# Compacting only the key word, with the rows of factors left in place and a looked-up order

### Which function is being tuned?

```python
def step(mat, t):                       # one of 200000 steps
    i, j, theta = t
    c = jnp.cos(theta); s = jnp.sin(theta)
    ri = mat[i]; rj = mat[j]
    mat = mat.at[i].set(c * ri - s * rj)   # indices past the last row are dropped
    mat = mat.at[j].set(s * ri + c * rj)
    return (mat, None)
mat, _ = jax.lax.scan(step, jnp.eye(256), (idx_i, idx_j, rots))
...
x = x + layernorm(x) @ mat.T + mix(layernorm(x))
x = x + ffn(layernorm(x))
```

### Which lines change?

The passes move only the key word, in which each word carries the distance that it has to go. The two factor arrays stay where they are. The rows of five numbers are laid by ScalarE and VectorE in four slots before the passes, in their first places, and stored while the passes run. After the passes the distance is taken out of the key word, the word's own number is added, and this order (125 x 3200 integers) is stored as a second array. In the rotation's loop GpSimd first gathers the entry of the order, one turn ahead, and then the row that it names; the index is computed one turn earlier. One of the two terms of R, a row scaled by a factor per partition, moves from GpSimd to ScalarE, after levels 1 and 2. In the preparation the first `tile()` stands behind the reduction of the angles, and the pieces are spread over more slots (the base at slot 17 in place of 10); the passes end at slot 46 as before.

```diff
+        self.order = nc.dram_tensor("write_order", (SEG * self.W, 1), I32, kind="Internal").ap()
...
+                def looked_up(turn, b):
                     g.wait_ge(s_ix, turn + 1); g.sem_inc(s_go, 1)
                     for x in X2:
-                        g.indirect_dma_start(out=got[:, x, :], out_offset=None, in_=wr.rows, in_offset=bass.IndirectOffsetOnAxis(ap=idx[:, x:x + 1], axis=0),
+                        g.indirect_dma_start(out=row[b][:, x:x + 1], out_offset=None, in_=wr.order, in_offset=bass.IndirectOffsetOnAxis(ap=idx[:, x:x + 1], axis=0),
+                                             bounds_check=SEG * wr.W - 1, oob_is_err=False).then_inc(s_row[x], 16)
+
+                def fetched(turn, b):
+                    for x in X2:
+                        g.wait_ge(s_row[x], turn * 16 + 16); g.sem_inc(s_go, 1)
+                        g.indirect_dma_start(out=got[:, x, :], out_offset=None, in_=wr.rows, in_offset=bass.IndirectOffsetOnAxis(ap=row[b][:, x:x + 1], axis=0),
                                              bounds_check=SEG * wr.W - 1, oob_is_err=False).then_inc(s_got[x], 16)
-                g.wait_ge(s_ln, 4)
-                fetched(0)
+                g.wait_ge(s_ln, 6)
+                looked_up(0, 0)
+                fetched(0, 0)
+                looked_up(1, 1)
                 g.memset(M[:, :, :], 0.0).then_inc(s_c, 1)
                 g.wait_ge(s_c, 2)
                 for k in range(2):
                     g.tensor_copy(M[:, k, k * P:(k + 1) * P], ident[:, :]).then_inc(s_c, 1)
-                fetched(1)
+                looked_up(2, 0)
+                fetched(1, 1)
...
                 def body(i, b):
-                    fetched(i + 2)
+                    g.wait_ge(s_ix, i + 4); g.sem_inc(s_go, 1)
+                    fetched(i + 2, b)
+                    looked_up(i + 3, 1 - b)
                     g.wait_ge(s_setup, i * 2 + 2); g.sem_inc(s_go, 1)
                     g.wait_ge(s_wts, i + 1); g.sem_inc(s_go, 1)
                     for x in X2:
                         g.tensor_scalar(r2[:, :], rowk[:, :], nxt[b][:, x, 1:2], nxt[b][:, x, 3:4], ALU.is_equal, ALU.mult).then_inc(s_gc, 1)
-                        g.wait_ge(s_own, i * 2 + (x + 1)); g.sem_inc(s_go, 1)
-                        g.tensor_scalar(r1[:, :], own[b][x][:, :], nxt[b][:, x, 4:5], None, ALU.mult).then_inc(s_gc, 1)
-                        g.wait_ge(s_gc, i * 4 + (2 * x + 2)); g.sem_inc(s_go, 1)
-                        g.tensor_tensor(RR[x][:, :], r1[:, :], r2[:, :], ALU.add).then_inc(s_R, 1)
+                        g.wait_ge(s_r1, i * 2 + (x + 1)); g.sem_inc(s_go, 1)
+                        g.wait_ge(s_gc, i * 2 + (x + 1)); g.sem_inc(s_go, 1)
+                        g.tensor_tensor(RR[x][:, :], r1[x][:, :], r2[:, :], ALU.add).then_inc(s_R, 1)
                         g.wait_ge(s_R, i * 2 + (x + 2)); g.sem_inc(s_go, 1)
...
+                def own_term(x, i, b):
+                    a.wait_ge(s_own, i * 2 + (x + 1))
+                    a.wait_ge(s_setup, i * 2 + 2)
+                    a.wait_ge(s_R, i * 2 + 1)
+                    a.activation(r1[x][:, :], own[b][x][:, :], ACT.Copy, scale=nxt[b][:, x, 4:5]).then_inc(s_r1, 1)
...
+                        if 1 <= k <= 2:
+                            own_term(k - 1, i, b)
...
+                    if not first:
+                        for x in X2:
+                            v.wait_ge(s_row[x], turn * 16)
...
+                indices(1, 1)
                 decoded(0, 0)
-                indices(1)
+                indices(2, 0)
...
-                indices(2)
+                indices(3, 1)
...
-                    indices(i + 3)
+                    indices(i + 4, b)
...
-BASE_SLOT, LAST_SLOT = 10, 46
+BASE_SLOT, LAID_SLOT, LAST_SLOT = 17, 19, 46
...
+                sp.wait_ge(ordered, 1)
+                sp.dma_start(wr.order.rearrange("(p w) c -> p (w c)", w=W), last_word).then_inc(so, 16)
+                sp.wait_ge(so, 32)
...
+                    if s == LAID_SLOT + 8:
+                        g.wait_ge(laid, 4)
+                        g.sem_inc(s_go, 1)
+                        g.iota(own[:, :].bitcast(I32), pattern=[[1, W]], base=0, channel_multiplier=W).then_inc(rowi, 1)
...
-                v.wait_ge(s_w, 32)
-                tile()
...
+                v.wait_ge(s_w, 32)
+                tile()
...
-                bit = scr[:, :].bitcast(I32)
-                v.scalar_tensor_tensor(ki[:, :], runs, 0.0, keep, ALU.max, ALU.mult)
+                bit, key = scr[:, :].bitcast(I32), kf[:, :].bitcast(I32)
+                assert at[0] == LAID_SLOT, at[0]
+                v.tensor_scalar(key, runs, 0.0, None, ALU.max)
                 link(v.tensor_copy(bit, slot))
-                link(v.tensor_scalar(bit, bit, 18, 1 << 30, ALU.logical_shift_left, ALU.bitwise_or))
-                link(v.tensor_tensor(ki[:, :], ki[:, :], bit, ALU.bitwise_or))
-                tile()
+                link(v.tensor_scalar(ki[:, :], bit, 18, 1 << 30, ALU.logical_shift_left, ALU.bitwise_or))
+                v.engine_nop().then_inc(formed, 1)
+                v.tensor_scalar(bit, key, D - 1, None, ALU.bitwise_and).then_inc(nums, 1)
+                tile()
+                second, third = own[:, :].bitcast(I32), joins[:, :].bitcast(I32)
+                v.wait_ge(laid, 1)
+                v.tensor_scalar(second, key, 8, D - 1, ALU.logical_shift_right, ALU.bitwise_and).then_inc(nums, 1)
+                tile()
+                v.wait_ge(laid, 2)
+                link(v.tensor_scalar(third, key, 16, 1, ALU.logical_shift_right, ALU.bitwise_and))
+                v.scalar_tensor_tensor(words[:, 0:W - 1, 2], third[:, 1:W], 0.25, third[:, 0:W - 1], ALU.mult, ALU.add).then_inc(nums, 1)
+                v.tensor_copy(words[:, W - 1:W, 2], third[:, W - 1:W]).then_inc(nums, 1)
+                tile()
+                v.wait_ge(laid, 3)
 
                 for b in range(BITS):
                     s = 1 << b
@@ -851,20 +899,12 @@
                     link(v.tensor_scalar(bit, now, 1 << (18 + b), None, ALU.bitwise_and))
                     link(v.scalar_tensor_tensor(then.bitcast(F32), bit, 0.0, now.bitcast(F32), ALU.is_equal, ALU.mult))
                     tile()
-                    v.copy_predicated(then[:, 0:W - s], bit[:, s:W], now[:, s:W])
-                    if b < BITS - 3:
-                        tile()
-                    v.copy_predicated(own[:, 0:W - s], bit[:, s:W], own[:, s:W])
-                    link(v.copy_predicated(joins[:, 0:W - s], bit[:, s:W], joins[:, s:W]))
+                    link(v.copy_predicated(then[:, 0:W - s], bit[:, s:W], now[:, s:W]))
                     tile()
-                v.engine_nop().then_inc(comp, 1)
                 assert at[0] == LAST_SLOT, at[0]
-                last_key, free = ((ki[:, :], kf[:, :].bitcast(I32)), (kf[:, :].bitcast(I32), ki[:, :]))[BITS % 2]
-                v.tensor_scalar(free, last_key, D - 1, None, ALU.bitwise_and).then_inc(nums, 1)
-                v.tensor_scalar(bit, last_key, 8, D - 1, ALU.logical_shift_right, ALU.bitwise_and).then_inc(nums, 1)
-                link(v.tensor_scalar(last_key, last_key, 16, 1, ALU.logical_shift_right, ALU.bitwise_and))
-                v.scalar_tensor_tensor(words[:, 0:W - 1, 2], last_key[:, 1:W], 0.25, last_key[:, 0:W - 1], ALU.mult, ALU.add).then_inc(nums, 1)
-                v.tensor_copy(words[:, W - 1:W, 2], last_key[:, W - 1:W]).then_inc(nums, 1)
+                link(v.tensor_scalar(last_word, last_word, 18, (1 << BITS) - 1, ALU.logical_shift_right, ALU.bitwise_and))
+                v.wait_ge(rowi, 1)
+                v.tensor_tensor(last_word, last_word, own[:, :].bitcast(I32), ALU.add).then_inc(ordered, 1)
...
-                    if s == LAST_SLOT:
-                        a.wait_ge(comp, 1)
+                    if s == LAID_SLOT:
+                        a.wait_ge(formed, 1)
                         a.activation(words[:, :, 3], own[:, :], ACT.Copy).then_inc(laid, 1)
+                    if s == LAID_SLOT + 1:
                         a.activation(words[:, :, 4], joins[:, :], ACT.Copy).then_inc(laid, 1)
-                        free = (kf[:, :].bitcast(I32), ki[:, :])[BITS % 2]
-                        for k, field in enumerate((free, scr[:, :].bitcast(I32))):
+                    for k, field in enumerate((scr, own)):
+                        if s == LAID_SLOT + 2 + k:
                             a.wait_ge(nums, k + 1)
-                            a.activation(words[:, :, k], field, ACT.Copy, scale=float(D)).then_inc(laid, 1)
+                            a.activation(words[:, :, k], field[:, :].bitcast(I32), ACT.Copy, scale=float(D)).then_inc(laid, 1)
```

More of the change, by code:

```diff
@@ L90, in rotation_matrix @@
         X2 = range(2)
-        number = sb("number", [P, 2]); past = sb("past", [P, 2]); inside = sb("inside", [P, 2]); begun = sb("begun", [P, 2, SEG]); shift = sb("shift", [P, 2])
-        at = sb("at", [P, 2]); idx = sb("idx", [P, 2], I32); got = sb("got", [P, 2, WORDS])
```

(45 more changed lines are left out.)

### What did one profiled run look like?

One profiled execution on the slowest core, in us unless ns is written; L12 is line 12 of the kernel. 1 busy time (PEld: TensorE's weight loads), 2 busy tenths in 40 slices (PEclk: granted clock), 3 DMA queues, 4 the chain that ended last, 5 costly groups with the idle time before them and its releaser, 6 DMA issues. The chain is left out here.

```text
span 2323.5 us, 41475 instructions
## 1 busy us (share of the span) xinstructions
PE 1998.3 (86%) x13758; PEld 1329.7 (57%) x13758; DVE 1496.9 (64%) x3637; ACT 1130.3 (49%) x2943; POOL 745.7 (32%) x815
## 2 busy tenths in 40 slices
PE   1768888875289999999997999999999199999997
PEld 0222333332179999999996455555555166666665
DVE  5898888883178888888886455556564224444333
ACT  1545666657256666666663555555554022222221
POOL 1101111110067676767674000303030333323321
PEclk8888999998789999999998999999999599999998
DMA  2000000001130000000001011212120322223200
GB/s 86 25 21 23 28 27 28 30 21 67 79 140 0 0 0 0 0 0 0 0 0 38 26 54 54 72 52 74 54 78 28 94 96 86 79 96 102 93 26 7
DMA packets 69318, 103.90 MB, mean 45 GB/s; under 512 B 15559, under 2 KB 58252, under 8 KB 68438
## 3 DMA queue, kind: packets, MB, share of 16 engines
q1 hardware_dynamic: 48531, 71.97, 9.4%
q0 software_dynamic: 20672, 30.38, 4.6%
HBM read 57.48 MB, written 49.98 MB: 46 GB/s over the span
## 5 line engine op out<-in xcount | busy, mean ns | idle before, releaser
L994 ACT ACTIVATE st_F<-st_ps_s 125x512 f32<-125x512 f32 x400 | 206.6, 603 | 129.0 <-PE st_ps_s L932 129.0
L1348 ACT ACTIVATE at_F<-at_ps_s 128x500 f32<-128x500 f32 x400 | 202.9, 600 | 127.0 <-PE at_ps_s L1206 127.0
L1691 PE MATMUL ex_y<-ex_w,ex_hT 128*128 128x256 f32 (+1 forms) x1024 | 227.5, 380 | 0.0
L1681 PE MATMUL ex_h<-ex_XT,ex_w 128*128 128x465 f32 (+1 forms) x512 | 213.3, 577 | 1.7 <-DMA ex_w<-in_w 1.7
L1691 PEld LDWEIGHTS ex_y<-ex_w,ex_hT 128*128 128x128 f32 (+1 forms) x1024 | 187.4, 185 | 32.5 <-issue 3.2
L1767 DVE TENSOR_TENSOR ex_yo<-ex_y,ex_b 128x256 f32<-128x256 f32 x64 | 27.2, 424 | 267.0 <-PE ex_y L1691 266.2
L1714 ACT ACTIVATE ex_hT<-ex_h,ex_b 128x465 f32<-128x465 f32 (+1 forms) x128 | 85.6, 669 | 177.5 <-PE ex_h L1681 177.5
L321 ACT ACTIVATE ST<-pss 128x128 f32<-128x128 f32 (+3 forms) x644 | 167.6, 260 | 5.1
L201 PE MATMUL pq<-QP 128*128 128x128 f32 (+1 forms) x1104 | 167.5, 274 | 0.0
L1681 PEld LDWEIGHTS ex_h<-ex_XT,ex_w 128*128 128x128 f32 x512 | 98.0, 192 | 113.2 <-issue 109.2
L201 PEld LDWEIGHTS pq<-QP 128*128 128x128 f32 x1104 | 153.3, 192 | 5.0
(11 more groups left out here) (361 smaller groups left out, 4813.6 us busy)
## 6 DMA issues: line engine op xcount, KB each, us to landing
ex_w<-in_w SPq DMA_DIRECT2D x16, 1024.0 KB, 9.5
write_rows<-st_big SPq DMA_DIRECT2D x1, 7812.5 KB
ex_xr<-expert_rows SPq DMA_DIRECT2D x8, 903.0 KB
st_xs<-in_x POOLq DMA_DIRECT2D x50, 125.0 KB, 2.4
xT_tiles<-st_XK POOLq DMA_DIRECT2D x50, 125.0 KB, 2.4
at_xT<-xT_tiles SPq DMA_DIRECT2D x25, 250.0 KB
at_xs<-in_x SPq DMA_DIRECT2D x25, 250.0 KB
x_rows<-x SPq DMA_DIRECT2D x25, 250.0 KB
```

Of the source, the lines that this page charges most:

```text
L994: a.activation(F[g][h][0:T, :], S[h][0:T, :], ACT.Square).then_inc(a_sq, 1)
L1348: a.activation(F[n % 2][h][:, :, :].rearrange("p g t -> p (g t)"), S[h][:, 0:2 * TW], ACT.Square).then_inc(a_sq, 1)
L1681: last = pe.matmul(p_h[n % 2][:, 0:hi - lo], w1s[:, b, k, f * P:(f + 1) * P], XT[b][:, k, lo:hi], start=(k == 0), stop=(k == KC - 1))
L1691: last = pe.matmul(p_y[n % 2][0:m, 0:C], hT[:, f, j * P:j * P + m], w2s[:, b, f, :], start=(f == 0), stop=(f == FC - 1))
```

### What were the times without the change?

| | us |
|---|---|
| median of 3 runs | 2324.58 (2324.19 to 2325.62) |
| the profiled execution, its time / its span | 2325.25 / 2323.5 |
| busy over the span: PE / DVE / ACT / POOL | 1998.3 / 1496.9 / 1130.3 / 745.7 |
| start: VectorE idle until the bias has landed | 22.8, to 28.2 |
| from the first to the last projection kept by VectorE (49 of them) | 47.6 to 567.8 |
| of it, 420 to 550: PE / DVE / ACT busy | 96.4 / 101.0 / 85.6 of 130 |
| after the passes: VectorE waits for TensorE | 20.3, to 558.8 |
| VectorE's last instruction of this stage | ends at 606.8 |
| the rotation's first instructions | 626.5 |
| the rotation's loop, 700 to 800: PE / DVE / ACT / POOL busy | 100.0 / 89.7 / 67.3 / 70.8 of 100 |
| one turn of the loop (785.30 to 798.28) | 12.98 |

### Did it help?

The kernel now needs 1.2% less time.

| | us |
|---|---|
| before, median | 2324.39 (2323.55 to 2325.62, 4 runs) |
| after, median | 2297.03 (2293.49 to 2300.92, 4 runs) |
| ratio after / before | 0.9883, 95% interval 0.9868 to 0.9898 |
| the profiled execution after, its time / its span | 2294.8 / 2293.1 |

What follows compares the result with a forecast made beforehand. First stage nearly balanced, VectorE's gain bounded by TensorE's pace; the rotation's loop by a ring over engines. 2324.6 - 51 (slots, store) + 8 (opening) + 16 (loop) = 2297.6 us; predicted 2297, between 2268 and 2322; faster 0.87.

Steps and rivals of the forecast that it cites:

- The slots begin 10 us earlier: Start of first stage: part of VectorE's 22.8 us wait takes the angles' reduction, so slots begin some 10 us earlier.
- Slots of 10.2 us fall to 9.3, 40 us in all: First stage: slots fall from about 10.2 to 9.3 us behind the words; the slots' end comes about 40 us earlier.
- TensorE's pace as the floor: First stage: VectorE's dropped work wins only down to TensorE's pace, about 8.6 us of work a slot.
- the four copies of 6.0 us on ScalarE even: First stage: four ScalarE copies no longer hold everything up behind the passes but lengthen four slots, about even.
- The store gives back 11: Barrier after first stage: the 63.2 us store held it from about 607 to 618; stored under the passes, gives back 11.
- The opening gets 8 us longer: Rotation's opening: a second gather in series and more issues on GpSimd cost about +8 us.
- The loop costs 0.35 us a turn, 16 in all: Rotation's 46 turns: the ring from NI through TensorE, VectorE's indices and GpSimd spans two turns; +0.35 us each, 16 in all.
- 1 us net to GpSimd: Each rotation turn: GpSimd gains two gather issues of about 1.4 us, loses two products of about 1 us; roughly +1 net.
- the sum of -27: Whole kernel: predicted changes of the stretches sum to -27 us, from 2324.6 to 2297.6 us.

### Why was the prediction right in its sum, and where its terms were off?

**The main cause.** In the profiled executions the first stage, its barrier included, ends 59 us earlier, and the rotation takes 33 us longer; with 4 us from the attention on that is 30 us, and 27 in the medians (2324.4 to 2297.0). In the first stage 50 tiles go through a software pipeline, one in each slot, and VectorE prepares the rotation's writes between. Such a slot takes 9.0 us even where VectorE has little to do: in a run that left seven of them free, they took 63.0 us with 2.4 us of VectorE's work in each, and after the change the slots of the passes, with 6.5 us of it (110.5 us from 360.4 to 511.1), took 8.9. What VectorE drops below that pace wins nothing in its own slot. Without the two factor moves nine of the twelve passes need one slot less: they took three slots of about 9.7 us, and now take two, of about 9.0 once the store is over. Seven of the nine freed slots went to the preparation, whose 11 slots had taken 11.2 us each. With the same work packed again into the old slots, and the freed ones left empty, the rotation began 23.5 us later than with the change, and the kernel took 2320.6 us. It still began 35.3 us earlier than before the change. So of the 59 us some 24 are the room that the removed work made for the preparation; 11 are the store, which no longer holds the barrier; and 24 stay in the slots without that room, where those of the passes came down to the pace and the wait of 20.3 us behind them is gone. TensorE's mean granted clock over the slots rose from 0.90 to 0.95 besides; no run separates what that is worth.

**"The slots begin 10 us earlier" failed.** The step took VectorE's 22.8 us wait at the start for room to reduce the angles. The wait had been for the bias, but the angles themselves landed only at 24.7 us, so the first projection is kept at 47.85 us, before at 47.62.

**"Slots of 10.2 us fall to 9.3, 40 us in all" was right in size and wrong in its split.** The step took TensorE's pace as the floor, some 8.6 us of work a slot, and 10.2 us for a slot before. The trace of before gives 8.2 (399.4 us busy from 47.6 to 567.8, 49 slots) and 10.6 a slot over all, 10.2 from the preparation's end to the passes'. In the slots left free TensorE was busy 7.9 of 9.0 us, so its work alone isn't the floor; there TensorE waited up to 1.1 us for ScalarE, and ScalarE up to 1.6 us for TensorE, and what sets the 9.0 wasn't separated. The end came 47.7 us earlier: against 9.0 us a slot, the preparation lost 22 us less (24.5 in 11 slots, now 2.5 in 19), the slots of the passes 45 less (41.4, now 3.4 won); the laying of the rows lost 8.5 us more than before (the step had called the four copies of 6.0 us on ScalarE even; they stand in four slots, and ScalarE's normalisation came 14.2 to 15.3 us apart there), and the slots beside the store 10.4 more, which the step didn't have at all.

**"The store gives back 11" held at the barrier.** VectorE's end to the rotation's first instruction fell from 19.7 to 8.6 us. Put behind the passes instead, the store moved the rotation's first instruction 16.6 us later and the kernel to 2313.4 us, although the slots then ended 4.3 us earlier. Beside the store, loads of x landed in 20.1 us in place of 2.3. The Trainium skill says in "DMA: Bandwidth & Descriptors", under "Issuing engines are not separate DMA queues", that transfers of all issuing engines run on the same 16 DMA engines and interleave; the trace agrees, with these two figures: SP issued the store and GpSimd the loads.

**"The opening gets 8 us longer" held.** From the rotation's first instruction to the first gather of its loop it went from 26.6 to 34.1 us, and to 27.0 with the lookup left out. The entries of the order, 128 of 4 bytes in a gather, landed in 2.6 us, the rows, 128 of 20 bytes, in 2.4, in series. The Trainium skill gives in "DMA: Bandwidth & Descriptors", under "Anatomy of one DMA", about 2.0 us as the fixed cost of a transfer issued by GpSimd, whatever its size; the trace agrees that the size doesn't count here, five times the bytes landing no later, and has 0.4 to 0.6 us more.

**"The loop costs 0.35 us a turn, 16 in all" had the right ring and too small a size.** The step held that a turn is set by a ring over the engines: GpSimd's matrix NI, TensorE, VectorE's index, GpSimd's gathers, and NI again. A turn went from 12.90 to 13.40 us, and the 46 turns with their ends cost 25.2 us. TensorE waited for GpSimd's matrix NI twice in every second turn, 0.33 us each time, where before it never did. With the gather let go as soon as the last rows are decoded, instead of behind the next index, a turn took 12.81 us and the kernel 2270.6: the loss was all of it the ring's, and none of it ScalarE's two products or the number of gathers. My reason for the size was wrong: I added 1 us net to GpSimd, but from the gather to the end of NI it grew only from 10.66 to 10.87 us, since the two issues added 2.5 us (5.04 in place of 2.51 from the first issue to the first product) and what left with the two products, or got shorter beside them, made up for 2.3. The rest sits in the ring's other links: index to gather 1.23 us in place of 1.03, the index behind its last operand 0.36 in place of 0.19, both where the change put more semaphore waits. That these add up to the whole was not shown.

**What no step held.** From the finished rotation to the attention's first square it took 30.4 us in place of 33.6. TensorE's granted clock at its end was 1.00 (1259 to 1264 us), where it was 0.55 at the same work before (1285 to 1290 us), and two matmuls there took 1.10 us in place of 2.04. With the preparation packed this stretch took 30.2 us, and with the store behind the passes 34.0, though the two kernels differ from the one after the change in the first stage alone. No run separated why.

So the sum of -27 met the median of -27.4 partly by errors that cancelled: the start too good by 10, the rest of the slots' gain too small by 18, the loop too cheap by 9, and 3 us at the attention that no term had.

### What carries over to other kernels?

When work is taken from an engine in a pipelined stage, first measure the slot that has none of it: that is the pace to compare with, and the gain is what the slots lose against it before less what they lose after, here 79 us and 31. Then give the freed slots to the stretch that stood farthest above that pace: with them left empty, 24 of the stage's 59 us were lost again, nearly all that the kernel had won.

Where a loop closes a ring over engines, put each transfer behind the event that it really needs. Here a gather waited for an index that only the following lookup uses; moving that one wait was worth 26 us, as much as the whole change.

### What did the runs show of the hardware that I had not expected?

A store of 8 MB beside the tile loads raised their landing from 2.3 to 20.1 us, yet cost the pipeline only 4.3 us in the end (there are four buffers for x; that they hide it is an argument, not a run). A slot can keep a pace that no busy share shows: in seven slots of 9.0 us without other VectorE work TensorE was busy 55.0 of 63 us, ScalarE 42.3 and VectorE 16.5. And with the two products of R put back on GpSimd, TensorE waited for R ten times in 300 us of the loop, up to 2.2 us at a time, and its mean granted clock there was 0.94, where it was 1.00 with the products on ScalarE.
